# A graph-attention layer and a gated state-space layer on 8 cores: a reordered opening, written-out orders in the middle and the scans, silus from tanh, and another split of the outer products

## The chip, the cores and the metric

The kernel runs on the 8 NeuronCores of one Trainium2 chip. Each core takes 2 of the 16 batches and does the same program on them; the cores exchange nothing. The metric is the device time in microseconds (us) of one execution, set by the slowest core. Cores have five engines with a queue of instructions each: TensorE (PE, with its weight loads as PEld), VectorE (DVE), ScalarE (ACT), GpSimd (POOL) and SyncE (SP, which here only issues DMAs).

## The reference

Per batch: `x` is 128 tokens x 128 features.

```
# layer 0, four rounds t:
q_base = elu(q_encoding @ w_qin.T + b_qin);  cmd = q_base @ w_qt[t].T + b_qt[t]
pl, pc = x @ w_pl.T + b_pl, xc @ w_pc.T + b_pc
joint  = [x, xc, pl * pc];  q, k, v = linear(joint), linear(joint) * (cmd @ w_pk.T + b_pk), linear(joint) * (cmd @ w_pv.T + b_pv)
score  = leaky(sum over 4 edge types i of (adj == i) * (q @ w1_i + k @ w2_i));  prob = softmax(score, masked adj == 0)
xc     = [xc, prob @ v] @ w_mu.T + b_mu           # after 4 rounds: x = x + [x, xc] @ w_cb.T + b_cb
# layer 1:
xr, gate = split(x @ W_in.T);  xc = silu(causal conv of 4 taps over (xr + t_emb));  xn = layernorm(xc)
Bm, Cm, dt = split(xn @ W_xproj.T);  a = 1 - 0.01 * tanh(dt @ W_dt.T + b_dt) * tanh(A_log);  Bd = Bm * min(norm(xn), 1)
h[t] = clip(h[t-1] * a[t] + Bd[t] x xn[t], -10, 10);  y[t] = C[t] . h[t];  x = x + ((y + D * xn) * silu(gate)) @ W_out.T
```

## The kernel before

One program, engines tied by semaphores, every engine's order written by hand.

**Opening.** SP loads the weight columns W in seven pieces (w0 to w6, cut by `W_CUTS`, issue in L283 to L291). ACT loads the mask row MROW, XT, ADJ, BITS, and later SMALL and W16 (L1076 to L1083). PE does eight matmuls on zeros (`stay_warm`, counts in `WARM`), the question product, the mask product (it needs MROW), three more on zeros, the four command products (w1), then pk/pv products, the folds of the query and key weights, and the product PL (L308 to L342). DVE has `masks(0)` (edge masks NM, from ADJ) ahead of `cmd`, L708 to L712. `mask_scores(0)` on PE needs them and opens the first slot.

**Slots.** Eight slots n (4 rounds x 2 batches). In each, PE does `rows_and_values`, `kept_context`, `turn`, `scores`, `context`, `values` and `mask_scores(n+1)`; DVE does `joint`, `both_sides` (R and L), `edges` (ES), `leaky` (EL), `row_maximum` (nmax); ACT does the exponentials and evictions.

**Middle.** After the last slot, per batch b: convolution, silu (batch 0 by tanh on ACT into TH and a product on DVE, batch 1 by ACT's Silu; the gates by ACT's Silu), layer norm, projections PRJ, step sizes th, decays, their products inv, the split of inv in bfloat16 parts p1, rest, p2 and Y3, and TRI, a triangle of ones scaled per row.

**Scans.** The state is cut in 16 units u (`UNITS`, 8 per batch) of 4 groups. For unit u: an outer product E(u) of XN and BT; `upper(u)` on PE (eight TRI,E matmuls and one with `bounds`); an eviction HI(u) on ACT; `lower(u)` on PE; `scan(u)` on DVE into V; `weighted(u)` on POOL; `collect(u)` on PE. Four PSUM banks turn over among the units and V has `NV` = 4 buffers, so scan(u) waits for the weighting of u - 4. E is made by POOL (units 0, 3 to 7), DVE (1, 2, 8 to 10) and ACT (11 to 15). Work for batch 1's start stands between the units of batch 0 in `side` (L654) and in DVE's list (L994 to L1066).

Of the kernel before, what the change touches and what calls it, by code (L numbers as in the profile page):

```python
# [21 lines left out]
P = 128  # L22
# [25 lines left out]
XS_GAIN = (2, 1)  # L48
MAGIC = 1597463007.0
ROOT_STEPS = 3  # L50
NV = 4
WARM = (8, 3, 2, 2, 2, 8)
ACT_UNITS = 11
# [26 lines left out]
W_CUTS = [0] + [AT[name][0] for name in ("wqt", "wq", "wpl", "wv", "wmun", "winx")] + [WIDE]  # L80
# [5 lines left out]
def build_program(nc, xT, adj, w128, mask, rows, ind, bits, small, w16, out):  # L86
    with ExitStack() as ctx:
# [90 lines left out]
        TH = sb("TH", [P, DI])  # L178
# [33 lines left out]
        def row(name, a=0, b=None):  # L212
# [15 lines left out]
            conv_product conv_tanh gate_product xs_ready gate_ready stats_ready moments_ready centred  # L228
# [23 lines left out]
        def e_engine(u):  # L252

            if u >= ACT_UNITS:
                return "act"
            return "dve" if u in (1, 2, 8, 9, 10) else "pool"
# [3 lines left out]
        def wait_e(eng, u):  # L260
            k = e_engine(u)
            if k == "act":
                eng.wait_ge(s["e_act_ready"], NST)
            elif k == "pool":
                eng.wait_ge(s["e_pool_ready"], E_ORDER[k].index(u) + 2)
            else:
                eng.wait_ge(s["e_dve_ready"], E_ORDER[k].index(u) + 1)
# [15 lines left out]
        def _(sp):  # L283
# [4 lines left out]
            for i in range(6):  # L288
                load_w(i)
# [8 lines left out]
        def _(pe):  # L298
# [8 lines left out]

            pe.wait_ge(s["idle_zeroed"], 1)  # L308
            stay_warm(WARM[0], 1)

            pe.wait_ge(s["w0_loaded"], 16)
            mm(bank[6][:, 0:B], w("wqin"), w("qenc")).then_inc(s["question_product"], 1)
            pe.wait_ge(s["consts_ready"], 1)
            pe.wait_ge(s["mask_loaded"], 16)
            mm(bank[0][:, 0:TOK], consts[0:1, 0:1].broadcast_to((1, P)), MROW[:]).then_inc(s["mask_product"], 1)
            stay_warm(WARM[1], 1)
            pe.wait_ge(s["w1_loaded"], 16)
            pe.wait_ge(s["q_base_ready"], 1)
            for t in range(T_ITER):
                x = mm(bank[6][:, 8 + t * B:8 + (t + 1) * B], w("wqt", t * D, (t + 1) * D), qbase[:])  # L320
            x.then_inc(s["cmd_product"], 1)
            stay_warm(WARM[2], 1)
            pe.wait_ge(s["cmd_ready"], 1)
            cf = cmd[:].rearrange("p t b -> p (t b)")
            mm(bank[6][:, 32:32 + SLOTS], w("wpk"), cf)
            mm(bank[6][:, 64:64 + SLOTS], w("wpv"), cf).then_inc(s["pkpv_product"], 1)
            stay_warm(WARM[3], 1)

            pe.wait_ge(s["w2_loaded"], 16)
            for c in range(3):  # L330
                x = mm(bank[4][:, c * TYPES:(c + 1) * TYPES], w("wq", c * D, (c + 1) * D), w("w1"))
            x.then_inc(s["query_fold_product"], 1)
            pe.wait_ge(s["key_edge_ready"], 1)
            pe.wait_ge(s["wedge_ready"], 2)
            for c in range(3):
                mm(bank[7][:, c * 32:c * 32 + SLOTS * TYPES], w("wk", c * D, (c + 1) * D),
                   gk[:].rearrange("p n k -> p (n k)"))
            mm(bank[7][0:RROWS, 96:96 + SLOTS], WEDGE[:, 0, :], w("bq").broadcast_to((P, SLOTS)), True, False)
            mm(bank[7][0:RROWS, 96:96 + SLOTS], WEDGE[:, 1, :], pkb[:], False, True).then_inc(s["key_fold_product"], 1)
            pe.wait_ge(s["x_loaded"], 16)  # L340
            pe.wait_ge(s["w3_loaded"], 16)
            mm(bank[5][:, 0:TOK], w("wpl"), XT[:].rearrange("p b t -> p (b t)")).then_inc(s["pl_product"], 1)  # L342
# [19 lines left out]
            def third_part(n):  # L362

                if n < B:
# [7 lines left out]
                mm(bank[U_BANK[n % B]][:, PC], w("wpc"), XC[:, n, :]).then_inc(s["pc_product"], 1)  # L372

# [148 lines left out]
            def upper(u):  # L522

                k = u % NBANKS
                if u >= NBANKS:
                    pe.wait_ge(s["v_ready"], u - NBANKS + 1)
                elif u < B:
                    pe.wait_ge(s["gate_ready"], u + 1)
# [4 lines left out]
                for g in range(GU):  # L533
                    if u == 0 and g == 0:
                        pe.wait_ge(s["e_pool_ready"], 1)
                    elif u == 0 and g == GU // 2:
                        wait_e(pe, u)
                    mm(bank[k][:, g * S:(g + 1) * S], E[:, u, g * P:(g + 1) * P], TRI[:, u // UPB, :], g == 0, False)
# [4 lines left out]
                mm(bank[k][:], *bounds(u, 0), False, True).then_inc(s["hi_product"], 1)  # L543

            def lower(u):

                pe.wait_ge(s["hi_ready"], u + 1)
                mm(bank[u % NBANKS][:], *bounds(u, 1), False, True, skip_group_check=True).then_inc(s["lo_product"], 1)
# [4 lines left out]
            def collect(u):  # L553
# [9 lines left out]
                if j == GU - 1:  # L563
                    x.then_inc(s["y_product"], 1)

# [804 lines left out]
```

## Time and profile before

| what | us |
|---|---|
| median of 3 runs | 114.59 (114.5 to 114.78) |
| the profiled execution | 114.21 |
| span of the cores in it | 109.7 to 112.4; slowest is core 2 |
| first scores of core 2 (PE `R,L`) | 20.87 |
| last slot's edge scores done, core 2 | 50.83 |
| first scan, last scan done, core 2 | 67.64, 107.9 |
| last OUT done, core 2 | 110.47 |

| engine | busy share of the span |
|---|---|
| PE | 87% |
| PEld | 65% |
| DVE | 64% |
| ACT | 32% |
| POOL | 32% |

The page counts matmul time with its pipeline, so PE's share is not its share at peak. What sets the end is read from the order of the instructions in time and from the chain of waits. The granted clock of TensorE is given as a share of 2.4 GHz: 1.00 is 2.4 GHz, 0.50 is 1.2 GHz.

### The profile page before, as it was taken

Reading aid. Unit: us, or ns where it says so; the run is one execution under the profiler, and the core shown is the slowest. Engines: PE = TensorE matmul, PEld = TensorE weight load, DVE = VectorE, ACT = ScalarE, POOL = GpSimd, SP = SyncE. Lnnn points to the kernel's source line nnn. Section 1 sums busy time; section 2 is a strip of 40 time slices with the busy share of each in tenths; the row PEclk is TensorE's granted clock in tenths of the full one; section 3 lists DMA queues with packets and bytes.
Section 4 is the critical chain, followed back from the end, with each engine's and each line's share of the span. In section 5 each row is a group of like instructions: output and inputs, shape, how many; then the busy total and the mean of one; then the engine's idle time right before and its main releaser. Section 6 shows DMA issues by size and latency. Waiting matters only on the chain.

```text
span 112.4 us, 1975 instructions; the slowest of 8 cores (109.7 to 112.4 us)
## 1 busy us (share of the span) xinstructions
PE 98.0 (87%) x733; PEld 72.5 (65%) x733; DVE 71.9 (64%) x190; ACT 36.3 (32%) x104; POOL 36.4 (32%) x54
## 2 busy tenths in 40 slices
PE   6996999799999999999989979934959994999961
PEld 2543897678878879786867648823736672675631
DVE  5402431768769778765637788989097996176781
ACT  5030001233433332422674035600252984123200
POOL 2000101000192000000204924299942786247640
PEclk9999999999999999999999999998599999999998
DMA  3799950000000000000000000000000000000001
GB/s 42 147 258 290 296 208 13 0 6 3 0 0 0 6 3 0 0 0 6 0 0 0 0 0 0 6 3 0 0 0 0 0 9 0 0 0 0 0 6 47
DMA packets 1948, 3.79 MB, mean 34 GB/s; under 512 B 241, under 2 KB 1154, under 8 KB 1938
## 3 DMA queue, kind: packets, MB, share of 16 engines
q1 hardware_dynamic: 1440, 3.21, 10.6%
q10 hardware_dynamic: 498, 0.44, 1.2%
q8 instruction: 6, 0.10, 0.3%
q14 instruction: 4, 0.03, 0.1%
HBM read 3.52 MB, written 0.13 MB: 33 GB/s over the span
## 4 chain that ended last, share of the span: by engine, by line
PE 67%; DVE 11%; DMA 8%; issue 6%; POOL 3%; ACT 2%; ACTq 0%; DVEq 0%; POOLq 0%
PE banks L300 65%; DMA ADJ<-adj 8%; DVE V L989 2%; POOL E L274 2%; DVE ES L760 1%; DVE TRI L680 1%; POOL HI L279 1%; DVE UCUT L680 1%; PE banks L399 1%; DVE HI L279 1%; ACT L1071 1%; PE banks L493 1%; DVE NM L680 1%; DVE E L274 1%; ACT JUNK L1071 0%
## 5 line engine op out<-in xcount | busy, mean ns | idle before, releaser
L989 DVE TENSOR_TENSOR_SCAN V<-banks,HI 128x512 f32<-128x512 f32 x16 | 19.2, 1212 | 7.2 <-PE banks L300 7.2
L279 POOL TENSOR_TENSOR HI<-V,CR 128x512 f32<-128x512 f32 x15 | 19.7, 1323 | 11.2 <-DVE V L989 11.1
L300 PE MATMUL banks<-TRI,E 128*128 128x128 f32 x128 | 19.2, 295 | 0.2 <-DVE E L274 0.2
L300 PEld LDWEIGHTS banks<-TRI,E 128*128 128x128 f32 x128 | 16.5, 200 | 3.1 <-issue 2.7
L1071 ACT ACTIVATE HI<-banks 128x508 f32<-128x508 f32 x16 | 9.5, 594 | 26.4 <-PE banks L300 26.3
L300 PE MATMUL banks<-idle 128*128 128x512 bf16 x25 | 10.0, 547 | 1.0 <-DVE idle L685 1.0
L300 PE MATMUL banks<-HI,W 128*32 128x128 f32 x128 | 6.7, 286 | 4.4 <-POOL HI L279 4.3
L300 PE MATMUL banks<-Y,BITS 128*128 128x512 bf16 x32 | 10.2, 395 | 0.1
L760 DVE TENSOR_REDUCE ES<-banks 128x128 f32<-128x512 f32 x8 | 5.5, 691 | 6.0 <-PE banks L300 6.0
L300 PE MATMUL banks<-XC,W 128*128 128x128 f32 x44 | 9.3, 294 | 0.0
L1237 POOL TENSOR_TENSOR root<-root_of,consts 128x1 f32<-128x1 f32 x2 | 1.1, 563 | 23.2 <-DVE root_of L680 23.2
L300 PEld LDWEIGHTS banks<-HI,W 128*32 128x32 f32 x128 | 2.6, 108 | 8.3 <-POOL HI L279 4.7
L300 PEld LDWEIGHTS banks<-XC,W 128*128 128x128 f32 x44 | 6.9, 198 | 0.1
L274 POOL TENSOR_TENSOR E<-XN,BT 128x512 f32<-128x512 f32 (+1 forms) x7 | 6.5, 942 | 1.6 <-DVE BT L677 1.6
L1071 ACT ACTIVATE PT<-banks 128x128 f32<-128x128 f32 x8 | 2.2, 278 | 12.1 <-PE banks L399 12.1
L300 PEld LDWEIGHTS banks<-idle 128*128 128x128 bf16 x25 | 3.0, 135 | 4.6 <-issue 2.9
L1071 ACT ACTIVATE E<-XN,BT 128x160 f32<-128x160 f32 x16 | 5.5, 416 | 0.0
L300 PE MATMUL banks<-XT,W 128*128 128x128 f32 (+1 forms) x22 | 5.1, 314 | 0.0
L683 DVE SCALAR_TENSOR_TENSOR PP<-banks,W,PL 128x128 f32<-128x128 f32 x8 | 2.8, 350 | 3.0 <-PE banks L300 2.9
L1071 ACT ACTIVATE VT<-banks,pvb,pv 128x128 f32<-128x128 f32 x8 | 3.6, 453 | 3.1 <-PE banks L300 3.1
L1071 ACT ACTIVATE EX<-EL,nmax 128x128 f32<-128x128 f32 x8 | 3.2, 402 | 3.5 <-DVE nmax L769 3.5
L1216 POOL TENSOR_SCALAR nA<-nA 128x16 f32<-128x16 f32 x1 | 0.3, 287 | 12.4 <-ACT nA L1071 12.4
(180 smaller groups left out, 190.5 us busy)
## 6 DMA issues: line engine op xcount, KB each, us to landing
ROWS<-rows SPq DMA_DIRECT2D x1, 912.0 KB, 11.4
W<-w SPq DMA_DIRECT2D x2, 384.0 KB, 7.1
W<-w SPq DMA_DIRECT2D x1, 512.0 KB, 11.3
W<-w SPq DMA_DIRECT2D x1, 320.0 KB, 10.1
W<-w SPq DMA_DIRECT2D x1, 288.0 KB, 9.8
XT<-xT ACTq DMA_DIRECT2D x1, 128.0 KB, 6.2
ADJ<-adj ACTq DMA_DIRECT2D x1, 128.0 KB, 8.5
W<-w SPq DMA_DIRECT2D x1, 128.0 KB, 9.1
```

The source lines that it names most:

```text
L274: return e.tensor_tensor(E[:, u, first * P:(first + groups) * P].rearrange("p (g n c) -> p g n c", n=NST, c=CG), x4, b4, ALU.mult)
L279: return e.tensor_tensor(HI[:, u, :].rearrange("p (g t) -> p g t", g=GU), V[:, u % NV, :].rearrange("p (g t) -> p g t", g=GU), CR[:, u // ...
L300: return nc.tensor.matmul(o, a, b, start=start, stop=stop, **k)
L399: nc.tensor.transpose(bank[U_BANK[n % B]][:, TP], PR[:, n, :], ident).then_inc(s["p_turned"], 1)
L493: x = nc.tensor.transpose(bank[4 + b][:, c * S:(c + 1) * S], XS[:, b, c * P:(c + 1) * P], ident)
L680: return nc.vector.tensor_scalar(o, a, s1, s2, op0) if op1 is None else nc.vector.tensor_scalar(o, a, s1, s2, op0, op1)
L683: return nc.vector.scalar_tensor_tensor(out=o, in0=a, scalar=sc, in1=b, op0=op0, op1=op1)
L760: nc.vector.tensor_reduce(ES[:, n, :], banks[:, 0:TYPES, cols(n % B)].rearrange("p k j -> p j k"), AX.X, ALU.max).then_inc(s["es_ready"], 1)
L989: nc.vector.tensor_tensor_scan(V[:, u % NV, :], bank[u % NBANKS], HI[:, u, :], 0.0, ALU.max, ALU.min).then_inc(s["v_ready"], 1)
L1071: return nc.scalar.activation(o, i, f, bias=bias, scale=scale, **k)
L1216: ts(nA[:, 1, :], nA[:, 0, :], -0.01, None, ALU.mult).then_inc(s["na_ready"], 1)
L1237: tt(root[:, 0, b:b + 1], root_of[:, 0, b:b + 1], consts[:, 3:4], ALU.pow).then_inc(s["norm_root"], 1)
```

## The change

- **Loads.** w1 becomes the command weights alone (256 KB) and goes on ACT's queue as its first DMA, ahead of MROW, XT, ADJ and BITS. w2 becomes wpk, wpv, wq, wk (512 KB) and is SP's second.
- **Opening on PE.** The query fold goes ahead of the pk/pv products; PL and the first `wpc` product go ahead of the key folds; `mask_scores(0)` goes behind the first slot's rows and values. Matmuls on zeros: 2, 2, 2 become 1, 1, none.
- **Opening on DVE.** `masks(0)` moves from ahead of `cmd` to ahead of the first `both_sides`; `joint(0)` goes ahead of the key folds' copy; `masks(1)` moves from behind `joint(0)` to behind `row_maximum(0)`; three memsets move behind `row_maximum(1)`.
- **Silus.** All four by ACT's Tanh and a DVE product (`silu_product`, `silu_gate`); Silu and the load of its table go. `gate` multiplies by 0.5 as well.
- **DVE to ACT.** `running_sums` (TRI), `first_part` and `second_part` become ACT copies. UCUT becomes a scalar_tensor_tensor.
- **Outer products.** DVE 0, 8, 9, 10; POOL 1 to 4 and 11; ACT 5 to 7 and 12 to 15, in portions between its evictions.
- **Orders.** Middle and scans have new lists on all four engines; collects of four units run together; NV is 6; the eight matmuls on zeros of the middle are two; `scan_bank` starts the units at bank 2.

```
-WARM = (8, 3, 2, 2, 2, 8)
-ACT_UNITS = 11
+WARM = (8, 3, 1, 1, 1, 2)
+ACT_RUNS = ((5, 8), (12, 16))
-W_CUTS = [0] + [AT[name][0] for name in ("wqt", "wq", "wpl", "wv", "wmun", "winx")] + [WIDE]
+W_CUTS = [0] + [AT[name][0] for name in ("wqt", "wpk", "wpl", "wv", "wmun", "winx")] + [WIDE]
...
-            for i in range(6):
+            for i in (0, 2, 3, 4, 5):
                 load_w(i)
...
             x.then_inc(s["cmd_product"], 1)
             stay_warm(WARM[2], 1)
+            pe.wait_ge(s["w2_loaded"], 16)
+            for c in range(3):
+                x = mm(bank[4][:, c * TYPES:(c + 1) * TYPES], w("wq", c * D, (c + 1) * D), w("w1"))
+            x.then_inc(s["query_fold_product"], 1)
             pe.wait_ge(s["cmd_ready"], 1)
...
+            mm(bank[5][:, 0:TOK], w("wpl"), XT[:].rearrange("p b t -> p (b t)")).then_inc(s["pl_product"], 1)
+            early_third_part(0)
             stay_warm(WARM[3], 1)
...
-            stay_warm(WARM[4], 1)
-            mask_scores(0)
             for n in range(SLOTS - 1):
                 rows_and_values(n)
+                if n == 0:
+                    mask_scores(0)
...
-            stay_warm(WARM[5], 3)
-            first_factors(0)
...
+            side = {0: lambda: first_factors(0), 1: lambda: (rows_of_bc(0), first_inputs(1)),
+                    2: lambda: (weights_everywhere(0), linear_part(0), turn_decay(1), first_inputs_everywhere(1)), 3: lambda: turn_products(1),
+                    4: lambda: (skip_part(0), add_linear(0)), 5: lambda: first_factors(1), 6: lambda: rows_of_bc(1),
+                    7: lambda: (weights_everywhere(1), linear_part(1), collects(0, 4)), 9: lambda: (skip_part(1), add_linear(1)),
+                    11: lambda: collects(4, 8), 13: lambda: [project_out(0, c) for c in range(OC)], 15: lambda: collects(8, 12)}
...
-            for c in range(OC):
-                project_out(B - 1, c)
+            collects(12, UNITS - 1)
+            project_out(B - 1, 0)
+            collect(UNITS - 1)
+            project_out(B - 1, 1)
...
-            v.wait_ge(s["adj_loaded"], 16)
-            masks(0)
             v.wait_ge(s["cmd_product"], 1)
...
             v.wait_ge(s["mask_kept"], 1)
+            v.wait_ge(s["adj_loaded"], 16)
+            masks(0)
             for n in range(SLOTS):
-                joint(n)
-                if n == 0:
-                    masks(1)
                 if n > 0:
+                    joint(n)
...
                 row_maximum(n)
+                if n == 0:
+                    masks(1)
+                if n == 1:
+                    nc.vector.memset(bound_sel[RESET_ROW:RESET_ROW + 1, 1, :], 1.0).then_inc(s["reset_ready"], 1)
...
+            def silu_gate(b):
+
+                v.wait_ge(s["gate_tanh"], b + 1)
+                stt(GATE[:, b, :], GATE[:, b, :], 1.0, bank[b][:, 0:OC * S], ALU.add, ALU.mult).then_inc(s["gate_ready"], 1)
...
+            a, b = W_CUTS[1], W_CUTS[2]
+            act.dma_start(W[:, a:b], w128[:, a:b]).then_inc(s["w1_loaded"], 16)
             act.dma_start(MROW[:], mask).then_inc(s["mask_loaded"], 16)
```

In the new order DVE has, from the first scan on: scan(0), normed(1), step_times_a(1), decay(1), inverse_decay(1), scan(1), own_group(1), products(1), causal(0), left_over(1), scan(2), input_weights(1), growth(1), output_weights(1), scan(3), all_parts(1), outer 8, scan(4), outer 9, scan(5), first_states(1), scan(6), outer 10, scan(7), causal(1), scan(8), gate(0, 0), scan(9) to scan(12), gate(0, 1), scan(13) to scan(15), weighting of unit 15, result(0), gate(1, 0), gate(1, 1), result(1). ACT has its outer products, in twos and threes, ahead of each eviction: turned(1), 2 outer, upper(0), step_size(1), 2 outer, upper(1), keep_rows(0), squares(1), keep_weights(0), 3 outer, upper(2), first_decays(1), 3 outer, upper(3), first_part(1), 3 outer, upper(4), second_part(1), 3 outer, and so on.

## Rows read from the trace of the kernel before

**Rows 1.** Chain of waits, core 2, start us, us, what: opening and scans
```profile
1.98 8.49 DMA ADJ<-adj
...
93.49 1.54 issue
```
**Rows 2.** Timeline, core 2, opening and first slot: start us, us, engine, line, operation [idle before]
```profile
4.72 1.21 PE L300 MATMUL banks<-MROW,consts 1*128 1x256 f32 x2
...
7.46 1.87 PE L300 MATMUL banks<-qbase,W 128*128 128x2 f32 x8
...
11.04 0.16 DVE L677 TENSOR_TENSOR cmd<-banks,W 128x8 f32<-128x8 f32 x1
...
12.31 0.23 DVE L680 TENSOR_SCALAR pk<-banks,W 128x8 f32<-128x8 f32 x1 [1.11 <-PE banks L300]
...
12.93 1.28 PE L300 MATMUL banks<-W 128*128 128x4 f32 x6
...
14.07 1.47 PE L300 MATMUL banks<-gk,W 128*128 128x32 f32 x6
...
16.20 0.30 DVE L736 COPY AREP<-banks 128x96 f32<-128x96 f32 x1 [1.65 <-PE banks L300]
...
18.82 0.63 PE L300 MATMUL banks<-XT,AREP 128*98 128x128 f32 x2
...
20.87 0.50 PE L300 MATMUL banks<-R,L 2*128 2x128 f32 x8 [0.15 <-DVE L L680]
...
22.28 0.38 PE L300 MATMUL banks<-NM,BITS 128*128 128x128 bf16 x4 [0.44 <-DVE ES L760]
...
22.49 0.29 DVE L769 TENSOR_REDUCE nmax<-EL 128x1 f32<-128x128 f32 x1
```
**Rows 3.** DMA queues (q1 SP's, q10 ACT's), core 2, 6 to 7 us: packets, MB, share
```profile
q1 hardware_dynamic: 79, 0.19, 72.5%
q10 hardware_dynamic: 76, 0.07, 22.7%
```
**Rows 4.** Busy by window, core 2, 0 to 7 us; last columns PE clock, DMA share, GB/s
```profile
0.00:7.00 7.00, 6.02 (x15) 2.50 (x15) 3.02 (x10) 2.17 (x5) 0.82 (x12) 1.00 0.65 128
```
**Rows 5.** The same view, core 3, 12 to 13 us
```profile
12.00:13.00 1.00, 1.00 (x6) 1.00 (x6) 0.30 (x5) 0.00 (x0) 0.00 (x0) 0.50 0.80 245
```
**Rows 6.** Timeline, core 2, middle
```profile
55.49 1.28 ACT L1071 ACT_TABLE_LOAD   x1
...
58.28 0.21 ACT L1071 ACTIVATE th<-PRJ 128x16 f32<-128x16 f32 x1
...
61.10 1.90 PE L300 MATMUL banks<-idle 128*128 128x512 bf16 x8
...
63.86 1.20 DVE L680 TENSOR_SCALAR UCUT<-UNEG,banks 128x32 f32<-128x32 f32 x1
...
67.64 1.22 DVE L989 TENSOR_TENSOR_SCAN V<-banks,HI 128x512 f32<-128x512 f32 x1 [0.54 <-PE banks L300]
```
**Rows 7.** Timeline, core 2, the stall before scan(4)
```profile
76.14 3.77 POOL L279 TENSOR_TENSOR HI<-V,CR 128x512 f32<-128x512 f32 x3
76.29 1.25 DVE L683 SCALAR_TENSOR_TENSOR rest<-p,W,inv 48x128 f32<-48x128 bf16 x1
...
77.88 2.08 PE L300 MATMUL banks<-TRI,E 128*128 128x128 f32 x8
```
**Rows 8.** Timeline, core 2, the scans: PE's units, ACT's outer products, DVE's scans
```profile
69.59 1.05 PE L300 MATMUL banks<-TRI,E 128*128 128x128 f32 x8
...
70.91 1.05 PE L300 MATMUL banks<-TRI,E 128*128 128x128 f32 x8
...
83.45 1.37 ACT L1071 ACTIVATE E<-XN,BT 128x160 f32<-128x160 f32 x4
...
99.95 1.22 DVE L989 TENSOR_TENSOR_SCAN V<-banks,HI 128x512 f32<-128x512 f32 x1 [0.65 <-PE banks L300]
...
101.83 1.22 DVE L989 TENSOR_TENSOR_SCAN V<-banks,HI 128x512 f32<-128x512 f32 x1 [0.65 <-PE banks L300]
```

More of the change, by code:

```diff
@@ L522, in upper @@
             def upper(u):
-                k = u % NBANKS
                 if u >= NBANKS:
@@ L564, in collect, with collects @@
                     x.then_inc(s["y_product"], 1)
+            def collects(a, b):
+                for u in range(a, b):
+                    collect(u)
             def skip_part(b):
@@ L955, in output_weights, with outer_dve @@
                 tt(CT[:, b, :], PRJ[:, b, NST:2 * NST], at[:, b, :], ALU.mult).then_inc(s["ct_ready"], 1)
-            ahead = list(E_ORDER["dve"])
-            def next_outer():
-                if ahead:
-                    u = ahead.pop(0)
-                    if u == UPB:
-                        v.wait_ge(s["bt_ready"], B)
-                        v.wait_ge(s["xn_ready"], B)
+            def outer_dve(u):
+                v.wait_ge(s["bt_ready"], u // UPB + 1)
+                v.wait_ge(s["xn_ready"], u // UPB + 1)
+                if u == 0:
+                    for first in (0, GU // 2):
+                        outer(nc.vector, 0, first, GU // 2).then_inc(s["e_dve_ready"], 1)
+                else:
                     outer(nc.vector, u).then_inc(s["e_dve_ready"], 1)
@@ L1003, in _ @@
             normed(0)
+            silu_gate(0)
             step_times_a(0)
@@ L1008, in _ @@
             products(0)
-            first_part(0)
+            silu_product(1)
+            input_weights(0)
+            outer_dve(0)
             left_over(0)
-            input_weights(0)
-            running_sums(0)
-            second_part(0)
+            spread(1)
+            all_parts(0)
+            moments(1)
+            variance(1)
             growth(0)
-            all_parts(0)
             output_weights(0)
             first_states(0)
-            next_outer()
-            spread(1)
-            next_outer()
-            moments(1)
-            variance(1)
-            scan(0)
+            silu_gate(1)
             centre(1)
             projections(1)
-            scan(1)
-            causal(0)
+            scan(0)
             normed(1)
@@ L1031, in _ @@
             inverse_decay(1)
-            scan(2)
+            scan(1)
             own_group(1)
             products(1)
-            scan(3)
-            first_part(1)
-            left_over(1)
-            second_part(1)
-            growth(1)
-            input_weights(1)
-            output_weights(1)
+            causal(0)
+            left_over(1)
+            scan(2)
+            input_weights(1)
+            growth(1)
+            output_weights(1)
+            scan(3)
+            all_parts(1)
+            outer_dve(8)
             scan(4)
-            all_parts(1)
-            running_sums(1)
+            outer_dve(9)
+            scan(5)
             first_states(1)
-            next_outer()
-            scan(5)
             scan(6)
-            next_outer()
+            outer_dve(10)
             scan(7)
-            next_outer()
+            causal(1)
             scan(8)
@@ L1255, in _ @@
             skip(0)
[L1256 to L1271 removed]
+            weigh(0)
+            cap_root(1)
+            weigh(1)
+            weigh(2)
+            weigh(3)
+            outer_pool(11)
+            weigh(4)
+            reorder(1, 0)
+            weigh(5)
+            reorder(1, 1)
+            weigh(6)
+            skip(1)
+            for u in range(7, UNITS - 1):
+                weigh(u)
 def bits_of(a):
```

306 lines of the change are left out of this document (163 added, 143 removed).

## The prediction, made before the changed kernel ran

> **What bounds the kernel now.** I read the chain of waits first, then the instructions in order of time around each gap in it, then the windows and the DMA queues. PE holds most of the chain, but it is rarely PE's own rate that counts: the chain passes PE, DVE, ACT and POOL in turn, so each stage is as long as its serial hand-overs. Three places stand out. In the opening the chain starts with the adjacency transfer, 1.98 to 10.47 [rows 1]: DVE has the edge masks ahead of `cmd`, so `cmd` runs at 11.04 although its product had ended at 7.46 + 1.87 = 9.33 [rows 2]. In the middle `th` waits on ACT until 58.28 behind a table load of 1.28 and an eviction of batch 1's convolution, and eight matmuls on zeros take 1.90 from 61.10 [rows 6]. In the scans POOL's queue holds the weightings behind outer products until 76.14, the matmuls after it run in 2.08 where eight take 1.05 elsewhere [rows 7, 8], and PE stands 1.54 at 93.49, where the list on DVE has `causal(1)` behind scan(9) [rows 1].
>
> **Opening, the load of w1.** The three transfers of w1, mask row and XT share ACT's queue in this order, and w1 (256 KB) now competes with SP's w2 (512 KB). The queues get an equal number of packets when both have work: 79 and 76 in one microsecond [rows 3]. w1 and w2 have 128 rows each, so w1 is through when about 79.5 + 256 + 512 = 848 KB have moved. Core 2 moved 128 x 7 = 896 KB in 7 us [rows 4], so that is at 6.6 to 6.8. The mask row stands behind w1 on its ring, and PE needs it for the mask product, with three matmuls on zeros and the command products behind. Before, the mask product ran at 4.72 and cost nothing. Now it starts when the mask row lands: I take 7.2, with 6.2 (equal packets, a quick core) and 8.7 (a tail of 1.9 behind the nominal time, as w1's landing shows before: 7.46 for some 530 KB, due at about 5.5) as bounds. From the mask product to the end of the command products PE needs 1.14 + 1.28 + 1.73 = 4.15, the first two being the pitch of the mask product and three zero matmuls, the last 1.87 less the overlap. So the command products end at 11.35, two microseconds later than before (9.33), but DVE takes them at once instead of at 11.04: the loss is 0.3 on the `cmd` step.
>
> Here a page bears on it. The trace shows equal packets on two queues [rows 3]. The Trainium skill, DMA: Bandwidth & Descriptors, Queues, rings and completion order, says that each DMA engine takes turns among its queues by the packet and consumes one ring in order. By that rule the mask row can't overtake w1, which speaks against this change; without it the mask row would land as before and the rival below would hold. The trace agrees as far as it goes.
>
> **Opening, from the command products' end to the first scores.** Before: from `cmd` at 11.04 to 20.87, 9.83 [rows 2]. After, from the product's end: one zero matmul and the query fold 0.28 + 1.14 (12.93 to 14.07), pk/pv products to `pk` 1.06 (12.31 less 11.25, PE's start 0.21 behind `cmd`), DVE's five small operations and AREP copy 1.17, first `wpc` product 0.1 + 0.53, zero matmul 0.42, key folds to the AREP copy 2.13 (14.07 to 16.20), copy 0.35, then rows to scores 2.05 before (18.82 to 20.87) and 2.6 now, since three value products and four mask products stand ahead of the scores and take 0.43 and 0.11 each at the lower clock. Sum 9.8. First scores: 11.35 + 9.8 = 21.15, against 20.87: **+0.3**. The edge masks (0.63) and PP are hidden behind the key folds. PE is at 1.2 GHz here: core 3 shows 0.50 at 12 to 13 us [rows 5] and the key folds last 1.47 there too; core 2's record says 1.00 in this stretch though its matmuls take the same times [rows 2, 4], so I go by durations. With fewer zero matmuls the rise may come later; bounds for the last step are 1.75 (all fast) and 3.0.
>
> **First slots.** `masks(1)` now stands behind `row_maximum(0)`, and `mask_scores(1)` on PE waits for it, with all of slot 1 queued behind. Before, that product ran at 22.28, right behind ES. Now: nmax ends at 22.49 + 0.29, four masks take 0.62, so 23.4: **+1.15**, all on the path. Three memsets behind `row_maximum(1)` delay PP(2) by about **+0.25** (0 to 0.3). Opening and first slots together: **+1.7**, with bounds +0.2 (mask row at 6.2, fast clock) and +3.7.
>
> **Middle.** From the last slot on I lay the new lists against the durations of the rows and of their neighbours. The load of the Silu table (1.28) goes; `th` can run when PRJ is there, 56.6 instead of 58.28, and the decays end about 1.1 earlier. This arrives as 1.0 at BT. The eight zero matmuls become two, -1.4. But `project(1)` now stands ahead of `upper(0)` and needs XST(1), which ACT has behind `second_part(0)`, which waits for `rest`: 62.3. So `upper(0)` starts at 62.8, only 0.65 earlier. UCUT (1.20 beside a POOL product) becomes about 0.3. silu_gate(1), centre(1) and projections(1) (0.42 + 0.46 + 0.26) go ahead of scan(0). First scan: 66.5 against 67.64, **-1.1** [rows 6].
>
> **Scans.** What is late next, in order. `first_inputs(1)` on PE waits for XN(1), 68.1, with `upper(2)` and `lower(1)` behind it: scan(1) at 70.1. `own_group` comes after scan(1), and PE waits for it before `upper(3)`; ACT then has three outer products ahead of `upper(3)` and `first_part(1)`, so `left_over(1)` holds DVE until 74.1 and scan(2) starts at 74.5, some 2 later than before. Then the gain comes: POOL has units 1 to 4 only and weights in time, no stop at 74 to 77, and scans 3, 4, 5 follow with 1.2 plus one outer product (0.68 to 0.93) each: scan(5) at 80.8. `rows_of_bc(1)` on PE waits for the start values, 82.8, scan(6) at 84.4, then weights and four collects, scan(7) at 87.7, scan(8) at 89.1. `causal(1)` is ready here: the 1.54 of [rows 1] is gone. From there PE's rate counts. A unit without collect is 1.32, with one 1.88 [rows 8], so a collect costs 0.56 alone; I take 0.40 when four run together (its eight matmuls less one switch). Seven units 9.24, eight collects 3.2, skip and linear part 0.95, product out 0.5, and a wait of 1.2 for `gate(0, 1)`, which stands behind scan(12): 15.1, less 0.6 as the last unit has nothing behind it: 14.5 (before, 7 x 1.88 + 1.54 + 0.95 less 0.6 = 15.0). Last scan at 103.6 against 106.7, -3.1. ACT's outer products (about 0.29 and 0.32 each from 1.37 for four of 160 columns, fewer columns here) fit beside this once PE's rate counts. The tail gets longer, since result(0) 0.28, gate(1,0), its product and the last collect now follow one another: last weighting 0.8 + scan 1.2, then 0.28 + 0.28 + 0.3 + 0.5 + 0.3 + 0.85 = 4.5 from the last scan to the last OUT, against 110.47 - 106.7 = 3.8: +0.7. Middle and scans together: -3.1 + 0.7 = **-2.4**. Bounds: -4.5 (every hand-over 0.15 shorter, sixteen of them) and -0.5 (two of the waits on DVE fall beside a POOL operation as `rest` does, 1.25 where 0.34 is its time alone [rows 7]).
>
> **Sum.** The profiled execution is 114.21 with a span of 112.4. 114.21 + 1.7 - 2.4 = 113.5. The median of the runs is 0.38 above the profiled one, so **113.9**.
>
> **Rivals.** (a) The mask row is held longer and the clock stays low through slot 0: it lands at 8.5 or later on the slowest core, +1.3 there and +0.4 in slot 0, so +1.0 over all: 115.6. It decides from a landing of about 7.9, where loss and gain meet. For it: w1's tail of 1.9 in core 2, and eight cores of which the slowest counts. Against it: quick cores with 848 KB moved by 6. Slower than before. (b) The mask row is not held (it is one packet, on one ring): commands end near 9.5, opening -0.15 in all, 112.0. For it: nothing in the rows shows the mask row's landing; against it: equal packets. (c) The clock falls in the middle or the scans. PE is left idle 2.0 to 2.5 in three places (66 to 68, 75.5 to 76.5, 80 to 82.5), and the zero matmuls went. Before, eight matmuls took 2.08 after a stop [rows 7], a loss of about 1.3 for the stretch: 115.2. Where [rows 7] show half speed after a stop of 3.4, the Trainium skill, TensorE: Matmul & The Clock Gate, The HAM clock gate, says that idleness halves the clock and activity restores it; it bears this rival out, and the trace agrees. (d) The hand-overs in the scans are shorter than I laid them: 111.8.
>
> **How the numbers follow.** Forecast 0.34, (a) 0.18, (b) 0.18, (c) 0.13, (d) 0.17. A difference of 0.3%, 0.34 us, is what a measurement of this kernel can tell from none. Of the forecast's 0.34, 0.20 lie under 114.25, 0.09 within, 0.05 above. Faster: 0.20 + 0.18 + 0.17 = 0.55. Same: 0.09 + 0.01 of (a) + 0.01 of (c) = 0.11. Slower: the rest, 0.34. The range leaves out the far ends of (a) with (c) together and of (b) with (d): 111.2 to 116.4. The forecast's own range is 113.0 to 114.8.
>
> **What would show it.** The mask product near 7.2 instead of 4.72 (at 4.7: rival b); `cmd` at 11.4; first scores at 21.2; `mask_scores(1)` 1.1 behind ES instead of 0.15; first scan 47.1 behind the first scores (46.8 before, + 1.4 in the slots, - 1.1 in the middle); scan(2) about 8 behind scan(0); no stop of over 1.5 between scan(8) and scan(15); matmuls of TRI,E at 1.05 for eight throughout. A mask product at 8.5, or TRI,E groups of 2 us, would make it wrong upward; a scan(5) less than 13 behind scan(0) would make it wrong downward.

## The result, and the profile after

The changed kernel took **129.34 us** (median of 4 runs, 128.72 to 129.48), the kernel before on the same chip 114.69 (114.5 to 114.91). The ratio is 1.128, 95% interval 1.125 to 1.131: slower by 12.8%, far outside the predicted range of 111.2 to 116.4. The spans of the cores are 117.3 to 127.5 us, and core 3 is the slowest. In some executions the cores of one die run longer at a lower granted clock; the ratios leave such executions out, and where one was profiled, a core of the other die is read.

The page of core 3 first: PE, the rows of the 40 slices for PE and its clock, and two groups (busy us, mean ns, idle time before).

```profile
PE 107.4 (84%) x723; PEld 84.4 (66%) x723; DVE 69.8 (55%) x187; ACT 40.0 (31%) x124; POOL 36.1 (28%) x52
...
PEclk9999999999999999999996555556999559999997
...
L995 DVE TENSOR_TENSOR_SCAN V<-banks,HI 128x512 f32<-128x512 f32 x16 | 19.5, 1221 | 15.8 <-PE banks L304 15.3
...
L304 PE MATMUL banks<-TRI,E 128*128 128x128 f32 x128 | 23.2, 339 | 0.7 <-ACT E L1072 0.7
```

The clock row has fives from slice 22 to 26, 70 to 86 us, and again near 100. The TRI,E products have a mean of 339 ns (295 before). DVE does the scans in 19.5 us (19.2 before), but waits 15.3 for PE (7.2 before).

The opening of core 3 in order of time (start us, us, engine, line, operation [idle before]). It answers to [rows 2].

```profile
7.65 1.19 PE L304 MATMUL banks<-MROW,consts 1*128 1x256 f32 x2 [2.87 <-DMA MROW<-mask]
...
10.02 1.71 PE L304 MATMUL banks<-qbase,W 128*128 128x2 f32 x8
...
11.77 0.17 DVE L690 TENSOR_TENSOR cmd<-banks,W 128x8 f32<-128x8 f32 x1 [5.99 <-PE banks L304]
...
21.93 0.81 PE L304 MATMUL banks<-R,L 2*128 2x128 f32 x8
...
22.81 0.69 DVE L768 TENSOR_REDUCE ES<-banks 128x128 f32<-128x512 f32 x1 [1.75 <-PE banks L304]
...
24.07 0.62 DVE L693 TENSOR_SCALAR NM<-ADJ 128x128 bf16<-128x128 int32 x4
...
24.75 0.61 PE L304 MATMUL banks<-NM,BITS 128*128 128x128 bf16 x4 [1.27 <-DVE NM L693]
...
25.68 0.63 PE L304 MATMUL banks<-XT,AREP 128*98 128x128 f32 x2
...
29.02 0.81 PE L304 MATMUL banks<-R,L 2*128 2x128 f32 x8
```

The mask row held PE for 2.87. The first scores start at 21.93 (before 20.87). Then the second start 7.09 behind the first, where it was 3.91 before (20.87 to 24.78). The scores of slot 1 still take 0.81 for eight products and XT,AREP 0.63 for two, where they take 0.50 and 0.38 later. The record of this core's clock says 1.00 there, but the same two durations stand beside a recorded 0.50 in another run (below, under the zero matmuls in PE's waits). So by its durations PE is at 1.2 GHz until about 33.

The middle and the scans of core 3, in order of time on DVE and PE:

```profile
67.72 1.14 DVE L696 SCALAR_TENSOR_TENSOR rest<-p,W,inv 48x128 f32<-48x128 bf16 x1
...
69.53 1.09 PE L304 MATMUL banks<-WXC,XST 128*128 128x48 f32 x4 [2.85 <-ACT XST L1072]
70.42 2.04 PE L304 MATMUL banks<-TRI,E 128*128 128x128 f32 x8
...
76.72 1.22 DVE L995 TENSOR_TENSOR_SCAN V<-banks,HI 128x512 f32<-128x512 f32 x1 [1.18 <-PE banks L304]
...
82.28 1.22 DVE L995 TENSOR_TENSOR_SCAN V<-banks,HI 128x512 f32<-128x512 f32 x1 [3.18 <-PE banks L304]
...
87.69 1.21 DVE L995 TENSOR_TENSOR_SCAN V<-banks,HI 128x512 f32<-128x512 f32 x1
...
97.82 0.27 PE L615 MATMUL banks<-IDENT,BT 128*16 128x128 f32 x1 [3.35 <-DVE HI L690]
```

And the windows of core 3 (window; its length; busy us of PE, PEld, DVE, ACT, POOL; granted clock, DMA share, GB/s):

```profile
60.00:68.00 8.00, 6.53 (x38) 4.81 (x37) 6.12 (x19) 3.25 (x11) 3.16 (x5) 0.99 0.00 0
68.00:88.00 20.00, 17.21 (x65) 13.17 (x66) 8.53 (x24) 7.83 (x26) 7.77 (x11) 0.50 0.00 0
88.00:98.00 10.00, 6.00 (x42) 4.73 (x42) 9.43 (x13) 4.02 (x12) 7.49 (x7) 0.98 0.01 2
98.00:106.00 8.00, 8.00 (x61) 6.04 (x60) 1.91 (x3) 3.02 (x9) 2.25 (x2) 0.57 0.00 1
```

The clock falls within the idle 2.85, at 68, and stands at 0.50 for twenty microseconds. Eight TRI,E products take 2.04 to 2.08 there, and scan follows scan at 5.6 and 5.4, where it was 2.15 and 2.49 before. Only a part of that is the clock: with the clock held, the same new order gives 3.80 and 4.35 (in the run with zero matmuls in PE's waits). After the idle 3.35 it falls a second time. The cores differ: cores 0 and 7 are back at 1.00 by 76 and need 64.7 and 61.7 from the last ES to the last OUT, the other six 69.3. What decides this isn't shown; the slowest core sets the time.

Stage by stage, slowest core against slowest core, in starts of the same instruction (ES are the edge scores of a slot on DVE, OUT the kernel's last operation):

| from, to | before | after | difference | predicted |
|---|---|---|---|---|
| first edge scores ES | 21.44 | 22.81 | +1.37 | +0.3 |
| to the last ES | 28.70 | 33.12 | +4.42 | +1.4 |
| to the first scan | 17.50 | 20.79 | +3.29 | -1.1 |
| to the last OUT | 42.54 | 48.51 | +5.97 | -1.3 |

The sum is 15.05, the difference of the two spans 15.1. The theory: nearly all of it is TensorE's clock. The change moves work so that PE stands idle for 2.85 to 3.35 us in places where it did not before, and takes out the matmuls on zeros which covered such places. The clock falls, and what follows is bound by PE at half rate. The rival: the new orders and transfers cost the time by themselves, and the low clock is only beside them.

### The profile page after: what moved, and what is told of

It reads as the page before. It is cut to its first block, busy times and chain, and to the rows that moved or that the text cites. A ratio compares the mean times of both kernels' runs of the same rounds, so it can differ in the third digit from the quotient of the medians.

```text
span 127.5 us, 1980 instructions; the slowest of 8 cores (117.3 to 127.5 us)
## 1 busy us (share of the span) xinstructions
PE 107.4 (84%) x723; PEld 84.4 (66%) x723; DVE 69.8 (55%) x187; ACT 40.0 (31%) x124; POOL 36.1 (28%) x52
## 2 busy tenths in 40 slices
DMA packets 1948, 3.79 MB, mean 30 GB/s; under 512 B 241, under 2 KB 1154, under 8 KB 1938
## 4 chain that ended last, share of the span: by engine, by line
PE 68%; DVE 15%; issue 6%; DMA 5%; ACT 2%; POOL 1%; DVEq 0%; POOLq 0%
PE banks L304 66%; DMA MROW<-mask 5%; DVE V L995 3%; DVE E L278 2%; DVE ES L768 1%; POOL HI L283 1%; DVE rest L696 1%; DVE HI L690 1%; DVE XN L696 1%; PE banks L410 1%; ACT E L1072 1%; DVE Z L696 1%; ACT L1072 1%; DVE NM L693 0%; PE banks L522 0%
## 5 line engine op out<-in xcount | busy, mean ns | idle before, releaser
L995 DVE TENSOR_TENSOR_SCAN V<-banks,HI 128x512 f32<-128x512 f32 x16 | 19.5, 1221 | 15.8 <-PE banks L304 15.3
L304 PE MATMUL banks<-TRI,E 128*128 128x128 f32 x128 | 23.2, 339 | 0.7 <-ACT E L1072 0.7
L304 PEld LDWEIGHTS banks<-TRI,E 128*128 128x128 f32 x128 | 20.8, 243 | 2.2 <-issue 1.7
L304 PE MATMUL banks<-Y,BITS 128*128 128x512 bf16 x32 | 12.0, 457 | 0.0
L304 PE MATMUL banks<-XC,W 128*128 128x128 f32 x44 | 10.8, 334 | 0.2 <-DVE AREP L741 0.2
L1072 ACT ACTIVATE E<-XN,BT 128x96 f32<-128x96 f32 (+1 forms) x32 | 10.1, 376 | 0.0
L304 PE MATMUL banks<-idle 128*128 128x512 bf16 x15 | 6.9, 594 | 1.0 <-DVE idle L698 1.0
L278 POOL TENSOR_TENSOR E<-XN,BT 128x512 f32<-128x512 f32 x5 | 5.7, 1149 | 1.7 <-DVE BT L690 1.7
L304 PE MATMUL banks<-NM,BITS 128*128 128x128 bf16 x32 | 3.8, 254 | 1.3 <-DVE NM L693 1.3
L304 PE MATMUL banks<-R,L 2*128 2x128 f32 x64 | 4.6, 365 | 0.0
L693 DVE TENSOR_SCALAR R<-banks,pick,right_bias 98x128 f32<-98x128 f32 x8 | 3.3, 410 | 2.2 <-PE banks L304 2.2
```

The lines of the kernel that those rows point to most:

```text
L278: return e.tensor_tensor(E[:, u, first * P:(first + groups) * P].rearrange("p (g n c) -> p g n c", n=NST, c=CG), x4, b4, ALU.mult)
L304: return nc.tensor.matmul(o, a, b, start=start, stop=stop, **k)
L693: return nc.vector.tensor_scalar(o, a, s1, s2, op0) if op1 is None else nc.vector.tensor_scalar(o, a, s1, s2, op0, op1)
L995: nc.vector.tensor_tensor_scan(V[:, u % NV, :], scan_bank(u), HI[:, u, :], 0.0, ALU.max, ALU.min).then_inc(s["v_ready"], 1)
L1072: return nc.scalar.activation(o, i, f, bias=bias, scale=scale, **k)
```

## The experiments

### The parts alone

**The new opening in the kernel before** (loads, PE's and DVE's opening lists with both `masks` moved, and `WARM`; middle and scans of before):

```
-WARM = (8, 3, 2, 2, 2, 8)
+WARM = (8, 3, 1, 1, 1, 8)
...
+            act.dma_start(W[:, a:b], w128[:, a:b]).then_inc(s["w1_loaded"], 16)
             act.dma_start(MROW[:], mask).then_inc(s["mask_loaded"], 16)
```

> The kernel before with the opening of the changed kernel alone (loads, order on PE and DVE up to slot 0, masks(1) behind row_maximum(0), one zero matmul where two stood); the middle and the scans are those of before. Theory A (TensorE's clock: it stays at 1.2 GHz about 10 us longer, since PE waits 2 to 3 us for the mask row, then over 1 us for the masks of slot 1, with fewer zero matmuls between): last edge scores at 55 to 57 instead of 50.8, time 119 to 121. Theory B (the serial steps of the prediction alone, +1.7): last edge scores at 52.5, time 116.3.

Measured: 120.39, ratio 1.045 (1.040 to 1.049), with the last edge scores done at 57.1 (50.8 before), near theory A. Its slowest core shows the wait for `masks(1)` and the slow second slot of the changed kernel:

```profile
22.23 0.81 PE L300 MATMUL banks<-R,L 2*128 2x128 f32 x8
25.05 0.61 PE L300 MATMUL banks<-NM,BITS 128*128 128x128 bf16 x4 [1.28 <-DVE NM L687]
29.32 0.81 PE L300 MATMUL banks<-R,L 2*128 2x128 f32 x8
```

From its last ES to the last OUT it takes 60.2, as before (60.0). So the opening's loss neither grows nor heals later.

**The new middle and scans in the kernel before** (everything else of the change reverted; of that edit the count of zero matmuls is shown, against the changed kernel):

```
-WARM = (8, 3, 1, 1, 1, 2)
+WARM = (8, 3, 2, 2, 2, 2)
...
```

> The changed kernel with the opening of before; the middle and the scans are the new ones. Theory A (clock at 1.2 GHz for most of the 25 us after the wait for project(1)): from the last edge scores to the last OUT 68 to 69 instead of 59.6, time 122 to 124. Theory B (the cost was the opening and what followed from it): 57 to 58, time 112 to 113.

Measured: 122.5, ratio 1.062 (1.057 to 1.068). From the last ES to the last OUT 69.3, as in the changed kernel (69.3). The two parts give 4.5 and 6.2 points of the 12.8; multiplied they make 1.110, two points short. In the profiled executions nothing is short: the slowest core's span is 6.5 and 8.4 over that of before, 14.9 together, where the changed kernel has 15.1. In the run with the new middle and scans only one core of eight needs the full 69.3, in the changed kernel six do. Whether the two parts also harm each other is not shown.

**Two instead of eight matmuls on zeros in the middle of the kernel before:**

```
-WARM = (8, 3, 2, 2, 2, 8)
+WARM = (8, 3, 2, 2, 2, 2)
```

> The kernel before with two instead of eight zero matmuls in the middle, nothing else. Theory A (those matmuls hold the clock): the clock falls between 60 and 70 on most cores, time 115 to 118. Theory B (they are only in the way, 6 x 0.22): 113.3.

Measured: 116.2, ratio 1.007 (1.003 to 1.010). On core 2 the first scan comes 17.28 behind the last ES, 17.50 before, at a granted clock of 1.00. The reason stands on its PE:

```profile
59.49 0.60 PE L300 MATMUL banks<-idle 128*128 128x512 bf16 x2
...
63.63 0.27 PE L598 MATMUL banks<-IDENT,BT 128*16 128x128 f32 x1 [1.56 <-DVE HI L677]
```

PE now waits 1.56 for HI: the six matmuls taken out, 1.4 of PE's time, stood beside DVE's work and hardly on the path. They brought 0.2 there, so the "-1.4" of the prediction was no gain. Core 1 shows why the ratio is above 1 all the same (window; its length; busy us of the engines; granted clock, DMA share, GB/s):

```profile
60.00:64.00 4.00, 4.00 (x15) 2.76 (x14) 3.80 (x10) 0.31 (x1) 3.49 (x6) 0.50 0.00 0
```

There the clock fell ahead of the scans, and from the last ES to the last OUT core 1 needs 60.7, where cores 0, 2 and 3 need 59.7 to 59.8. Cores 4, 5 and 7 of the other die fell between 60 and 72 as well; in the kernel before core 6 alone did. That supports theory A: without these matmuls the clock falls on more cores.

### The clock

**Zero matmuls in PE's waits, in the changed kernel.** This adds work and takes none away: 13 ahead of `project(1)`, then 8, 5, 4 and 14 at four waits of the scans, each into the bank that the next unit overwrites.

```
             turn_convolved(1)
+            stay_warm(13, 2)
             project(1)
...
-            side = {0: lambda: first_factors(0), 1: lambda: (rows_of_bc(0), first_inputs(1)),
+            side = {0: lambda: first_factors(0), 1: lambda: (rows_of_bc(0), fill(8, 2), first_inputs(1)),
```

> The changed kernel with 44 more zero matmuls on PE, all where it waits: 13 ahead of project(1), then 8, 5, 4 and 14 ahead of first_inputs(1), first_inputs_everywhere(1), upper(5) and rows_of_bc(1), in the bank of the next unit. Theory A (clock): no stretch at 0.50 after 60 us, from the last edge scores to the last OUT 58 to 61 instead of 68.9, time 119 to 122. Theory B (the new orders themselves are slow): zero matmuls cost their time or nothing, 129 to 131.

Measured: 119.02, ratio to before 1.035 (1.029 to 1.041): 44 added matmuls take some 10 us off the changed kernel (129.34). The slowest core of it:

```profile
60.00:68.00 8.00, 7.85 (x43) 5.02 (x41) 6.19 (x16) 3.50 (x13) 3.69 (x5) 1.00 0.00 0
68.00:88.00 20.00, 19.45 (x127) 13.97 (x127) 14.37 (x31) 11.18 (x36) 11.41 (x13) 1.00 0.00 1
...
98.00:106.00 8.00, 6.72 (x74) 5.43 (x74) 5.08 (x5) 3.13 (x7) 5.22 (x5) 1.00 0.00 0
```

and its PE where the changed kernel went slow:

```profile
65.78 2.32 PE L304 MATMUL banks<-idle 128*128 128x512 bf16 x10
68.15 0.65 PE L304 MATMUL banks<-WXC,XST 128*128 128x48 f32 x4
68.63 1.12 PE L304 MATMUL banks<-TRI,E 128*128 128x128 f32 x8
```

The same window of twenty microseconds is at 1.00 instead of 0.50, and DVE gets 14.37 done in it instead of 8.53. The order of the real work is unchanged, so the rival falls for this stage. From the last ES to the last OUT it takes 59.46, 9.84 less than the changed kernel and 0.6 less than before. The first scan comes at 18.28 behind the last ES (before 17.50), and from there the last OUT at 41.18 (42.54). What is left over 1.00 in this run is the opening, where nothing was added. On this core the record shows the low clock there too:

```profile
24.00:28.00 4.00, 4.00 (x25) 3.67 (x24) 1.43 (x5) 0.30 (x2) 0.00 (x0) 0.50 0.02 4
```

XT,AREP takes 0.63 for two at 24.25 and the second scores 0.81 at 27.59, the durations that core 3 of the changed kernel has beside a record of 1.00.

**The same in the kernel with the new middle and scans alone:** 13, 8, 5, 4 and 10 zero matmuls.

```
-                    4: lambda: (skip_part(0), add_linear(0)), 5: lambda: first_factors(1), 6: lambda: rows_of_bc(1),
+                    4: lambda: (skip_part(0), add_linear(0), fill(4, 5)), 5: lambda: first_factors(1), 6: lambda: (fill(10, 7), rows_of_bc(1)),
```

> The opening of before with the new middle and scans (122.50), and 40 zero matmuls in PE's waits (13, 8, 5, 4 and 10). Theory A (the clock is the whole loss of the new middle and scans): no stretch at 0.50 after 60 us, last edge scores to last OUT 58.5 to 59.5, time 114 to 115. Theory B (part of the loss is in the orders): 116 to 118 with the clock at 1.00.

Measured: 114.23, ratio **0.990** (0.985 to 0.994), from 1.062 without them. At full clock the new middle and scans are a gain, though a small one. What makes the middle late is read on DVE of its slowest core:

```profile
61.34 1.63 DVE L278 TENSOR_TENSOR E<-XN,BT 128x256 f32<-128x256 f32 x2
62.90 1.15 DVE L699 SCALAR_TENSOR_TENSOR rest<-p,W,inv 48x128 f32<-48x128 bf16 x1
...
68.27 1.02 DVE L699 SCALAR_TENSOR_TENSOR CEN<-XS,mv,ROWS 128x256 f32<-128x256 f32 x1
...
69.39 1.21 DVE L996 TENSOR_TENSOR_SCAN V<-banks,HI 128x512 f32<-128x512 f32 x1
```

`rest` takes 1.15 where it takes 0.34 later in the same run, and CEN of batch 1 takes 1.02 ahead of scan(0), 0.47 for batch 0. Both stand beside work of POOL: `rest` beside its outer products, CEN beside its XD product at 68.28. Together that is 1.4 more of DVE ahead of the first scan, which is late by 1.9 against the forecast (+0.78 for -1.1). That they are slow because of POOL, and that they set the first scan, was not tested by a run of its own.

### The opening

**The mask row ahead of w1 on ACT's queue**, in the new opening alone:

```
+            act.dma_start(MROW[:], mask).then_inc(s["mask_loaded"], 16)
             a, b = W_CUTS[1], W_CUTS[2]
             act.dma_start(W[:, a:b], w128[:, a:b]).then_inc(s["w1_loaded"], 16)
-            act.dma_start(MROW[:], mask).then_inc(s["mask_loaded"], 16)
```

> The kernel before with the new opening (120.39), and the mask row ahead of w1 on ACT's queue. Theory A (the row was held behind w1, which costs its landing less 4.7, and PE's idleness there keeps the clock low): mask product at 4.7 on every core, command products at the landing of w1 at 7 to 8, first scores 1.5 to 2.5 earlier, time 117.5 to 119. Theory B (w1's own landing is what counts, the row hides behind it): first scores as in the new opening alone, 120 to 121.

Measured: 119.1, ratio 1.029 (1.024 to 1.035), where the new opening had 1.045.

```profile
4.72 1.21 PE L300 MATMUL banks<-MROW,consts 1*128 1x256 f32 x2
...
9.66 1.86 PE L300 MATMUL banks<-qbase,W 128*128 128x2 f32 x8 [2.33 <-DMA W<-w]
...
21.73 0.81 PE L300 MATMUL banks<-R,L 2*128 2x128 f32 x8
```

The mask product is back at 4.72, yet the command products start at 9.66, only 0.36 to 0.67 earlier than with the row behind w1 (10.02 to 10.33). The first scores come 0.5 earlier in the slowest core (21.73 for 22.23), not the 1.5 to 2.5 of theory A. The reason is w1, in the lists of transfers (us from issue to landing) of core 3 of the changed kernel and of this run's core 4:

```profile
W<-w ACTq DMA_DIRECT2D x1, 256.0 KB, 5.6
```

```profile
W<-w ACTq DMA_DIRECT2D x1, 256.0 KB, 8.1
```

In the changed kernel ACT issues w1 first, at 1.01, and it lands at 6.6; over the cores of the runs with this order it lands at 3.9 to 7.1. Behind the mask row it is issued at 1.55 and lands at 9.65 (7.7 to 9.7 over the eight cores). So w1 wasn't late in the changed kernel, only the mask row was, and moving the row ahead took back from w1 most of what it gave. Why 1 KB ahead costs w1 about 3 us is not shown.

**`masks(1)` right behind `masks(0)`**, in the new opening alone:

```
             masks(0)
+            masks(1)
             for n in range(SLOTS):
...
-                if n == 0:
-                    masks(1)
```

> The kernel before with the new opening (120.39), and masks(1) right behind masks(0) instead of behind row_maximum(0). Theory A (the wait of 1.3 in slot 0 also keeps PE from the activity that raises the clock): mask_scores(1) 0.2 behind ES, clock up by 24 to 26 instead of 30 to 32, time 116.5 to 118.5. Theory B (only the serial wait counts): 1.2 less, 119.2, and the clock rises at 30 as before.

Measured: 117.67, ratio 1.020 (1.014 to 1.025).

```profile
22.14 0.81 PE L300 MATMUL banks<-R,L 2*128 2x128 f32 x8
...
23.85 0.59 PE L300 MATMUL banks<-NM,BITS 128*128 128x128 bf16 x4 [0.18 <-DVE ES L762]
...
27.79 0.50 PE L300 MATMUL banks<-R,L 2*128 2x128 f32 x8
```

The wait of 1.28 is 0.18, and the second scores run in 0.50 instead of 0.81. The ratio falls by 2.5 points, 2.8 us, for a wait of 1.1; the rest is read as the clock, from the durations. Without the edit the NM products still take 0.61 to 0.63 at 25 to 31 us; with it they take 0.40 from 29.11. On five of the eight cores the slots now take 28.95 from the first ES to the last, 0.26 over before, which is what the prediction gave the three memsets.

**Mask row, masks and more zero matmuls together**, in the new opening alone:

```
-WARM = (8, 3, 1, 1, 1, 8)
+WARM = (8, 10, 3, 2, 2, 8)
```

> The new opening alone, with the edge masks of slot 1 right behind those of slot 0, the mask row ahead of w1 on ACT's queue, and PE's zero matmuls put back and raised: 10 instead of 3 behind the mask product, 3 instead of 1 behind the command products, 2 instead of 1 in two more places. With the masks alone it took 1.020 of before, with the mask row alone 1.029. Theory A (what the new opening still costs is TensorE's clock, which PE's waits and the missing zero matmuls keep at 1.2 GHz): with the 2.33 ahead of the command products filled, the clock rises before slot 1 as it does before; first scores near 21.3, second scores at most 4.4 behind them, and the time is 114.5 to 115.5, ratio 0.995 to 1.005 of before. Theory B (the waits for the loads are the cost, the clock only a sign of it): w1 still lands at 9.5 and zero matmuls add work ahead of the command products; matmuls of the first slots still at the low rate, ratio 1.015 to 1.03.

Measured: 117.38, ratio 1.020 (1.013 to 1.028): no better than the masks alone. Theory A, that the fill would bring the clock back, missed. Cores 4, 5 and 6 of the profiled execution, in this order:

```profile
5.87 3.79 PE L300 MATMUL banks<-idle 128*128 128x512 bf16 x10
9.49 0.95 PE L300 MATMUL banks<-qbase,W 128*128 128x2 f32 x8
...
22.80 0.50 PE L300 MATMUL banks<-R,L 2*128 2x128 f32 x8
```

```profile
4.85 2.33 PE L300 MATMUL banks<-idle 128*128 128x512 bf16 x10
9.32 1.05 PE L300 MATMUL banks<-qbase,W 128*128 128x2 f32 x8 [2.14 <-DMA W<-w]
...
27.61 0.50 PE L300 MATMUL banks<-R,L 2*128 2x128 f32 x8
```

```profile
5.87 4.30 PE L300 MATMUL banks<-idle 128*128 128x512 bf16 x10
...
26.86 0.53 PE L300 MATMUL banks<-R,L 2*128 2x128 f32 x8
```

Core 4 began slowly, so its ten zero matmuls took 3.79 and reached to w1's landing; PE has no wait there, its first scores are at 18.74 and the second 4.1 behind. Core 5 was already fast, so the same ten took 2.33; PE then stood 2.14, the clock was at 0.50 from 12 to 26, and the second scores come 5.95 behind the first. A count of zero matmuls covers a time at one clock only. But the wait for w1 doesn't explain the clock: core 6 had none either, its ten took 4.30, and its clock was at 0.50 from 14 to 26 with the second scores 5.97 behind. Core 3, without a wait too, has them 5.64 behind, and core 0, with a wait of 1.38, only 4.22. All eight cores fall to 0.50 somewhere between 10 and 18. What decides how long they stay there remains open, and so does the cause of the opening's last two points.

**Both repairs in the changed kernel** (this opening, and the 40 zero matmuls in the scans):

> The changed kernel with both repairs: in the opening the masks of slot 1 behind those of slot 0, the mask row first on ACT's queue and zero matmuls 8, 10, 3, 2, 2; in middle and scans the 40 zero matmuls. Theory A (both losses of the changed kernel are the clock's): ratio 0.985 to 0.995 of before, about 113.5 to 114.5, where the changed kernel took 1.128. Theory B (the orders themselves cost, or the two parts harm each other): 1.01 or more.

Measured: 116.21, ratio 1.007 (1.003 to 1.011), from 1.128. It misses the band of theory A by 1.2 points, and the place is the opening: in the stretch from the last ES to the last OUT core 7 has 59.61, better than before (60.04), but its first scores start at 20.14 and the second 5.3 behind, where it was 3.9. The masks' repair without the moved mask row was not run in the changed kernel.

### What of the change is worth keeping

**`cmd` ahead of the edge masks, in the new middle and scans with the zero matmuls**, with the loads and the zero matmuls of before:

```
-            v.wait_ge(s["adj_loaded"], 16)
-            masks(0)
             v.wait_ge(s["cmd_product"], 1)
...
             ts(pvb[:], pv[:], w("bv"), None, ALU.mult).then_inc(s["pv_bias_ready"], 1)
+            v.wait_ge(s["adj_loaded"], 16)
+            masks(0)
```

> The new middle and scans with 40 zero matmuls in PE's waits and the opening of before (0.990 of before), with one more edit: DVE's edge masks of slot 0 and their wait for the adjacency stand behind the pk/pv steps instead of ahead of cmd. cmd then runs at 9.5 instead of 11.04. Theory A (the query fold's load w2 ends at about 12.9 and sets the key folds, so that an earlier cmd only makes pk/pv wait less): first scores at most 0.3 earlier, ratio 0.985 to 0.992. Theory B (the chain adjacency, masks, cmd, key folds is what sets the first scores, as the chain of waits says): first scores 1.2 to 1.5 earlier, ratio about 0.978.

Measured: 112.75, ratio 0.978 (0.971 to 0.986). My theory A, that w2's landing would hold the query fold until 12.9, fell. In the slowest core:

```profile
9.44 0.17 DVE L693 TENSOR_TENSOR cmd<-banks,W 128x8 f32<-128x8 f32 x1 [3.66 <-PE banks L304]
...
11.59 1.28 PE L304 MATMUL banks<-W 128*128 128x4 f32 x6
...
20.18 0.52 PE L304 MATMUL banks<-R,L 2*128 2x128 f32 x8
```

The query fold runs at 11.59 with no wait, so w2 was there. `cmd` is at 9.44 instead of 11.30 in the run without this edit, the first scores at 20.18 instead of 21.79.

**The same edit alone in the kernel before, and the combined kernel again, side by side on one chip:**

> The kernel before with one edit: DVE's edge masks of slot 0 and their wait for the adjacency stand behind the pk/pv steps instead of ahead of cmd. Loads, zero matmuls, middle and scans are those of before. Theory A (the one good step of the new opening is to take cmd off the adjacency): cmd near 9.4 instead of 11.0, first scores 1.2 to 1.6 earlier, ratio 0.985 to 0.990. Theory B (cmd comes earlier but the clock, lower by the new place of PE's short waits, or a later load takes it back): ratio 0.995 or more.

Measured: 113.81, ratio 0.986 (0.982 to 0.990), in the band of theory A. On the slowest core (4) `cmd` is at 9.28 and the first scores are at 20.02, 0.85 before those of the kernel before and less than the 1.2 to 1.6 of the theory.

> The same kernel as best1 (0.978 of before on another chip: new middle and scans with 40 zero matmuls, and cmd ahead of the edge masks), beside the one edit alone on the same chip. If both steps are real and add up (0.990 of the first by itself): 0.978 again, 1.0 to 1.2 points below the run with the one edit alone. If the first reading was of a favourable chip: within 0.5 points of it.

Measured: 112.95, ratio **0.978** (0.974 to 0.982). The two steps, 1.4 points for `cmd` and 1.0 for middle and scans at full clock, make 2.4, the 2.2 measured within the intervals. This kernel beats both others: 2.2% under before and 13% under the changed one.

## Why the prediction was wrong, point by point

**The mask row held by w1: right in kind, a little short.** Forecast for the mask product 7.2, bounds 6.2 to 8.7; measured 7.65 on the slowest core. w1 landed at 6.6 there, as the text had it (6.6 to 6.8), and the row behind it. On core 2 w1 landed at 4.2 already and the mask product ran at 4.72, so the sum by equal packets holds for the slow cores only. The order fits what the prediction cites from the Trainium skill (DMA: Bandwidth & Descriptors, Queues, rings and completion order): on both cores the row's product ran behind w1's landing. From the command products' end to the first scores I had 9.8; it was 10.2 (11.73 to 21.93). So +0.3 became +1.06 by the scores themselves, within my bounds for the terms. But the comparison was with the wrong alternative: I set the new chain against `cmd` at 11.04. With before's loads the step off the adjacency was worth 1.4% by itself; in the changed kernel the held mask row put the command products from 7.46 to 10.02, and with that spent it.

**The first slots: the step that was mis-sized.** "mask_scores(1) 1.1 behind ES" was right: 24.75 against ES's end at 23.50 is 1.25. The slots were to lose 1.4 and lost 4.42. The prediction counted the wait and left the clock to "+0.4 in slot 0" of rival (a). The durations show PE at 1.2 GHz until about 33 us, and taking away the wait of 1.1 gives back 2.8.

**The middle: wrong.** -1.1 forecast, +3.29 measured, +0.78 at full clock. Two steps failed. The zero matmuls were booked as 1.4 gained, but in the kernel before, taking them out gained 0.2 where the clock held, since PE then waited for HI, and lost 0.7 on core 1, where it fell. And `rest` and CEN were taken at 0.34 and 0.46, though the text had the row which shows `rest` at 1.25 beside POOL [rows 7] and used it only for a bound in the scans.

**The scans: right at full clock, and worthless without it.** Forecast from first scan to last OUT -1.3; with the clock held it is -1.36 (41.18 against 42.54), scan(2) came 8.15 behind scan(0), where the text had 8, scan(5) 14.42 (14.3) and the last scan 36.99 (37.1). So laying out lists against durations works at a held clock. One check failed: a stop of 1.91 remains ahead of scan(13), where none was to be over 1.5.

**Rival (c), the clock: the failed step of the whole.** It named the cause and the three idle places, had [rows 7] before it, and drew 1.3 us and a chance of 0.13 from them. The run with fills puts it at 9.84 for middle and scans. The error was to read [rows 7] as one slow group of 2.08, about 1.0 too long, and to price three stops together at little more than that. In the changed kernel the low clock outlasted one wait by twenty microseconds: four units in a row took 2.04 to 2.08, and all of PE's work between them was as slow, in a stretch in which DVE's scans waited for it. The trace agrees with the rule which that rival cites (the Trainium skill, TensorE: Matmul & The Clock Gate, The HAM clock gate) in its direction: the clock fell in or behind PE's idle times of 2.85 and 3.35, and with these filled it stayed at 1.00. How long it stays low was the number that mattered, and I had taken it from the single mild case in the profile. The sum put the clock at nothing in the middle and the scans, and their bounds (-4.5 to -0.5) did not contain it, so the range could not hold the +9.26 that these stages measured.

## What to carry to other kernels

Before moving or removing anything that keeps TensorE busy, list the idle times that the new order gives it (2.85 and 3.35 us here), and price each one as the whole stage behind it at half rate, not as one slow group; then try matmuls on zeros there, as 44 of them were worth 10 us here. A fill is a time and not a count: the same ten covered 4.30 us on one core and 2.33 on another. Look at all cores, since the slowest sets the time and the clock of one core says little of the others. And where a change is several moves, price the moves one by one against the kernel as it is: one move of DVE's masks was worth 1.4% by itself, and the held mask row, the later `masks(1)` and the low clock took back more than that.

## What the runs showed of the hardware

- The granted clock stayed at 0.50 for 68 to 88 us of the changed kernel although PE was busy 17.21 of these 20 us. In the kernel before, core 2 stood at 0.50 from about 78 to 81 only, behind a wait of 3.41. I had not expected a busy PE to stay slow for so long.
- In openings the record of the clock can say 1.00 while the durations say otherwise: two XT,AREP products take 0.63 at 25.68 and 0.38 later on core 3 of the changed kernel, in a stretch recorded as 1.00, and 0.63 on core 5 of the run with fills, recorded as 0.50. There the durations were used.
- Cores of one execution can begin at different rates: ten zero matmuls took 2.33 on core 5, 3.79 on core 4 and 4.30 on core 6 of one run.
- w1 of 256 KB, beside 512 KB on SP's queue, landed at 6.6 as the first of ACT's queue (core 3, changed kernel) and at 9.65 as the second, behind 1 KB (core 4, mask row ahead); in the kernel before its 384 KB were there by 7.46 as the second of SP's.
